# A GNN layer with its edges sorted on the chip: the turned one-hot matrices are made from slots that are read back along the partitions

## What was changed

A sorted chunk's slot numbers and weight parts are now put side by side (`lay`), turned once by PE, and stored to a table in HBM with the slots along the row. For each group SyncE reads four rows of it: the slot numbers, the same for all partitions, into `lo_wide`, and the weight parts into the last three partitions of `hotT`. VectorE makes the turned one-hot matrix itself by comparing `lo_wide` with the partition's number. PE's four transposes a group, ScalarE's copy of them and its placing of the weights are gone. The PSUM bank of the transposes becomes a second bank for the window sums; `hot32` has five buffers and `hotT` six. GpSimd waits for PE ahead of every second group only, for the group g - 5 in place of g - 6.

```diff
+        slot_table = nc.dram_tensor("slot_table", [1 + SPLITS, TABLE, SLOT], BF16).ap()
...
-        w_parts = sb("w_parts", [128, TABLE, SPLITS], BF16)
+        lay = sb("lay", [128, 1 + SPLITS, CMAX], BF16)
+        layT = sb("layT", [CMAX, 1 + SPLITS, SLOT], BF16)
...
-        hot = sb("hot", [128, HOT_RING, GT, 128], BF16)
-        hot32 = sb("hot32", [128, 4, GT, LO])
-        hotT = sb("hotT", [128, TURNED, GT * 128], BF16)
+        hot = sb("hot", [128, 3, GT, LO + 1], BF16)
+        hot32 = sb("hot32", [128, HOTS32, GT, LO])
+        lo_wide = sb("lo_wide", [128, AHEAD, GT * SLOT], BF16)
+        hotT = sb("hotT", [128, AHEAD, GT * SLOT], BF16)
...
-        turn_ps = ps("turn_ps", [128, 512])
-        hotT_ps = turn_ps[:, 0:256].bitcast(BF16)
-        restT_ps = turn_ps[0:V * WIN, 256:320].bitcast(BF16)
         flat_ps = [t[:].rearrange("p v c -> p (v c)") for t in sort_ps]
+        layT_ps = [t[0:CMAX, 0:256].bitcast(BF16).rearrange("p (v s) -> p v s", v=1 + SPLITS) for t in flat_ps]
+        restT_ps = [t[0:V * WIN, 256:320].bitcast(BF16) for t in flat_ps]
...
-        seg_ps = ps("seg_ps", [128, 512])
-        y_banks = [e_ps[1], turn_ps, pre_ps[0], e_ps[0], turn_ps, pre_ps[0]]
+        seg_ps = [ps(f"seg_ps{i}", [128, 512]) for i in range(2)]
...
+        def seg_bank(m):
+            return seg_ps[m % 2 if m < TIGHT else 0]
...
+            by_tile = slot_table.rearrange("v t s -> t v s")
+            def store_slots(k):
+                n = FULL[k]
+                sp.wait_ge(layT_ready, k + 1)
+                t0 = nc.values_load_multi_w_load_instructions(
+                    queue_i[0:1, k:k + 1], engines=(ENG.SP,), min_val=0, max_val=EP * COL0[k] // SLOT,
+                    skip_runtime_bounds_check_because="no more full tiles than edges / 128")[1][0] if k else 0
+                where = bass.ds(t0, n) if k else slice(0, n)
+                sp.dma_start(by_tile[where], layT[0:n]).then_inc(lay_stored[k % 2], 16)
+                sp.wait_ge(lay_stored[k % 2], 16 * (k // 2 + 1))
+                if k == CHUNKS - 1:
+                    sp.dma_start(by_tile[FLUSH:TILES], layT[n:n + WIN]).then_inc(lay_stored[1 - k % 2], 16)
+                    sp.wait_ge(lay_stored[1 - k % 2], 16 * ((k - 1) // 2 + 2))
+            for g in range(GROUPS):
+                if g == 0 or chunk_of(g) != chunk_of(g - 1):
+                    store_slots(chunk_of(g))
+                if g >= AHEAD:
+                    sp.wait_ge(*first_done(g - AHEAD))
+                    sp.wait_ge(hotT_ready, g - AHEAD + 1)
+                slots = slot_table[:, GT * g:GT * g + GT, :].rearrange("v t s -> v (t s)")
+                sp.dma_start(lo_wide[:, g % AHEAD, :], slots[0:1].to_broadcast([128, GT * SLOT])).then_inc(slots_in[g % AHEAD], 16)
+                sp.dma_start(hotT[LO:128, g % AHEAD, :], slots[1:1 + SPLITS]).then_inc(slots_in[g % AHEAD], 16)
...
+                if k:
+                    act.wait_ge(layT_ps_ready, k)
+                A.activation(lay[:, 1, 0:c], bank[:, 0, 0:c], ACT.Copy)
+                if k < CHUNKS - 1:
+                    A.activation(rest[:], bank[:, :, n:n + WIN], ACT.Copy).then_inc(rest_ready, 1)
+                act.wait_ge(w_split, k + 1)
+                A.activation(lay[:, 0, 0:c], lo_i[:, 0:c], ACT.Copy)
+                A.activation(lay[:, 2:4, 0:c], w_rest[:, 1:3, 0:c], ACT.Copy).then_inc(w_parted, 1)
+            def turn_lay(k):
+                act.wait_ge(layT_ps_ready, k + 1)
+                if k:
+                    act.wait_ge(lay_stored[(k - 1) % 2], 16 * ((k - 1) // 2 + 1))
+                A.activation(layT[0:laid(k)], layT_ps[k % 2][0:laid(k)], ACT.Copy).then_inc(layT_ready, 1)
+            def turn_rest(k):
+                act.wait_ge(restT_ps_ready, k)
+                A.activation(restT[:], restT_ps[(k - 1) % 2], ACT.Copy).then_inc(restT_ready, 1)
...
-            def place_weights(g):
+            def convert(g):
                 act.wait_ge(hot_ready, g + 1)
-                if g == 0 or chunk_of(g) != chunk_of(g - 1):
-                    act.wait_ge(w_parted, chunk_of(g) + 1)
-                A.activation(hot[:, g % HOT_RING, :, LO:128], w_parts[:, GT * g:GT * g + GT, :], ACT.Copy).then_inc(w_placed, 1)
-            def convert(g):
-                if g >= 4:
-                    act.wait_ge(*seg_done(g - 4))
-                A.activation(hot32[:, g % 4], hot[:, g % HOT_RING, :, 0:LO], ACT.Copy).then_inc(hot32_ready, 1)
-            def turned(g):
-                act.wait_ge(*turn_done(g))
-                if g >= TURNED:
-                    act.wait_ge(*first_done(g - TURNED))
-                if g in CARRY_AT:
-                    A.activation(restT[:], restT_ps, ACT.Copy).then_inc(restT_ready, 1)
-                A.activation(hotT[:, g % TURNED, :], hotT_ps, ACT.Copy).then_inc(hotT_ready, 1)
+                if g >= HOTS32:
+                    act.wait_ge(*seg_done(g - HOTS32))
+                A.activation(hot32[:, g % HOTS32], hot[:, g % 3, :, 0:LO], ACT.Copy).then_inc(hot32_ready, 1)
...
+                if m >= 1:
+                    convert(m - 1)
                 silu1(m)
                 if 2 <= m <= TIGHT:
                     silu2(m - 2)
                 if m == TIGHT:
                     silu2(m - 1)
-                if TIGHT < m < GROUPS - 2:
-                    turned(m + 2)
-                if TIGHT < m < GROUPS - 3:
-                    place_weights(m + 3)
-                convert(m)
+                for name, k, i in TENSOR.get(m, ()):
+                    if name == CARRY:
+                        turn_rest(k)
+                    elif name == LAY:
+                        turn_lay(k)
...
-                if g >= RING:
-                    pool.wait_ge(*first_done(g - RING))
+                if g >= RING and g % 2 == 0:
+                    pool.wait_ge(*first_done(g + 1 - RING))
...
+                elif name == LAY:
+                    pe.wait_ge(w_parted, k + 1)
+                    if k:
+                        pe.wait_ge(restT_ready, k)
+                    for v in range(1 + SPLITS):
+                        last = nc.tensor.transpose(layT_ps[k % 2][0:laid(k), v, :], lay[:, v, 0:laid(k)], ident_b[:])
+                    last.then_inc(layT_ps_ready, 1)
+                elif name == CARRY:
+                    pe.wait_ge(rest_ready, k)
+                    pe.wait_ge(layT_ready, k)
+                    nc.tensor.transpose(restT_ps[(k - 1) % 2], rest[:].rearrange("p v b -> p (v b)"), ident_b[:]).then_inc(restT_ps_ready, 1)
...
+                if m >= TIGHT:
                     pe.wait_ge(agg_added, m * GT)
+                elif m >= 2:
+                    pe.wait_ge(agg_added, (m - 1) * GT)
                 for j in range(GT):
-                    last = mm(seg_ps[:, j * LO:(j + 1) * LO], e2[:, m % 2, j * HID:(j + 1) * HID],
-                              hot32[:, m % 4, j, :], True, True)
+                    last = mm(seg_bank(m)[:, j * LO:(j + 1) * LO], e2[:, m % 2, j * HID:(j + 1) * HID],
+                              hot32[:, m % HOTS32, j, :], True, True)
...
-            def turn(g):
-                pe.wait_ge(w_placed, g + 1)
-                if g >= 1:
-                    pe.wait_ge(hotT_ready, g)
-                for j in range(GT):
-                    last = nc.tensor.transpose(hotT_ps[:, j * 128:(j + 1) * 128], hot[:, g % HOT_RING, j, :], ident_b[:])
-                if g in CARRY_AT:
-                    pe.wait_ge(rest_ready, CARRY_AT[g])
-                    last = nc.tensor.transpose(restT_ps, rest[:].rearrange("p v b -> p (v b)"), ident_b[:])
-                return last
...
-                if m + 2 < GROUPS:
-                    last = turn(m + 2)
-                    if m > TIGHT:
-                        last.then_inc(hotT_ps_ready, 1)
+                    last = second_layer(m - 2)
...
-                    if n - SORTS in SIGNALLED:
-                        dve.wait_ge(sort_mm, SIGNALLED.index(n - SORTS) + 1)
-                    else:
-                        dve.wait_ge(step_ready, SORT_STEP[n - SORTS] + 2)
+                    dve.wait_ge(sort_mm, n - SORTS + 1)
...
             def one_hots(g):
-                if g >= HOT_RING:
-                    dve.wait_ge(*turn_done(g - HOT_RING))
-                    dve.wait_ge(hot32_ready, g - HOT_RING + 1)
-                D.tensor_tensor(pairs(hot[:, g % HOT_RING]),
-                                iota1_b[:].rearrange("p (a b) -> p a b", b=2).unsqueeze(1).to_broadcast([128, GT, 64, 2]),
-                                lo2[:, GT * g:GT * g + GT, :].unsqueeze(2).to_broadcast([128, GT, 64, 2]),
+                if g >= 3:
+                    dve.wait_ge(hot32_ready, g - 2)
+                D.tensor_tensor(pairs(hot[:, g % 3]),
+                                iota1_b[:].rearrange("p (a b) -> p a b", b=2)[:, 0:63].unsqueeze(1).to_broadcast([128, GT, 63, 2]),
+                                lo2[:, GT * g:GT * g + GT, :].unsqueeze(2).to_broadcast([128, GT, 63, 2]),
```

(128 more changed lines are left out.)

## The computation

```python
edge_in = jnp.concatenate([h[row], h[col], dist], axis=1)    # h: 3125 x 64; 53125 edges; dist is edge_weight1
e = jax.nn.silu(edge_in @ eW1 + eb1)                         # eW1: 129 x 128
e = jax.nn.silu(e @ eW2 + eb2)
agg = jax.ops.segment_sum(e, row, num_segments=h.shape[0])   # row is src, unsorted for the kernel
node_in = jnp.concatenate([h, agg], axis=1)
out = jax.nn.silu(node_in @ nW1 + nb1) @ nW2 + nb2
x = _layernorm(x + out, axis=-1)
```

## Baseline

| what | value |
|---|---|
| median of three runs | 665.73 us (664.05 to 668.45) |
| the profiled execution | 665.53 us, its span 663.7 us |
| granted TensorE clock, mean | 0.969 |
| PE busy | 592.9 us (89%) |
| VectorE (DVE) busy | 480.4 us (72%) |
| GpSimd (POOL) busy | 459.6 us (69%) |
| ScalarE (ACT) busy | 307.5 us (46%) |
| chain that ended last | POOL 49%, DVE 20%, issue 17%, PE 9%, DMA 3% |
| ScalarE's copy of the turned matrix (L538) | 110 times, 596 ns each |
| ScalarE's placing of the weights (L525) | 110 times, 228 ns each |

### One profiled run, no edit

How to read it: one execution, slowest core, us unless ns; L and a number is a source line. 1 busy time by engine, 2 the same in 40 slices (tenths; PEclk the granted TensorE clock), 3 DMA queues, 4 the chain that set the end, 5 groups by cost and what they waited for, 6 DMA issues and landing times.

```text
span 663.7 us, 15562 instructions
## 1 busy us (share of the span) xinstructions
PE 592.9 (89%) x4815; PEld 469.2 (71%) x4815; DVE 480.4 (72%) x1582; ACT 307.5 (46%) x707; POOL 459.6 (69%) x459
## 2 busy tenths in 40 slices
PE   5887899978989999998999899999998898889995
PEld 3455677856778887777777677777777777768774
DVE  5988999999998899979786977689644423223255
ACT  6532634443545454544444444444445444545555
POOL 2017777778677777777777777777777777777730
PEclk9898989979999999998999999989999999999997
DMA  4301111111111111111111111111111111118621
GB/s 110 102 8 49 49 53 48 50 45 44 37 53 51 48 53 49 49 53 48 49 48 54 46 51 48 49 50 49 52 53 53 53 53 52 52 54 46 59 34 50
DMA packets 17077, 34.15 MB, mean 51 GB/s; under 512 B 8118, under 2 KB 9335, under 8 KB 17000
## 3 DMA queue, kind: packets, MB, share of 16 engines
q0 software_dynamic: 14080, 28.86, 17.9%
q1 hardware_dynamic: 2478, 3.36, 1.9%
q10 hardware_dynamic: 442, 0.93, 0.5%
HBM read 30.67 MB, written 2.40 MB: 50 GB/s over the span
## 4 chain that ended last, share of the span: by engine, by line
POOL 49%; DVE 20%; issue 17%; PE 9%; DMA 3%; DVEq 1%; ACTq 0%; POOLq 0%
POOL q_rows L661 49%; DVE load_hot L1126 5%; PE pre_ps L669 3%; PE e_ps L669 2%; DMA q_rows<-q_table,q_index 2%; PE sort_ps L669 2%; DVE agg L1187 1%; DVE row_hot L1122 1%; DVE col_hot L1121 1%; PE seg_ps L669 1%; DVE count L987 1%; DVE place L1022 1%; DVE slot L1027 1%; DVE hot L1172 1%; DMA x_sb<-in_x_dram 1%
## 5 line engine op out<-in xcount | busy, mean ns | idle before, releaser
L661 POOL DMA_INDIRECT q_rows<-q_table,q_index x440 | 456.1, 1036 | 178.1 <-issue 131.4
L1187 DVE TENSOR_TENSOR agg<-agg,seg_ps 128x125 f32 x416 | 93.6, 281 | 120.2 <-PE seg_ps L669 117.5
L538 ACT ACTIVATE hotT<-turn_ps 128x512 bf16<-128x512 bf16 x110 | 65.6, 596 | 245.4 <-PE seg_ps L669 238.9
L669 PE MATMUL pre_ps<-hotT,p_table 128*128 128x128 bf16 x1320 | 156.7, 223 | 0.1
L669 PE MATMUL pre_ps<-ident_f,q_rows 128*128 128x128 f32 x440 | 125.6, 285 | 27.2 <-DMA q_rows<-q_table,q_index 26.1
L669 PE MATMUL seg_ps<-hot,e 128*128 128x125 f32 x880 | 125.3, 287 | 15.2 <-DVE agg L1187 15.1
L669 PEld LDWEIGHTS pre_ps<-hotT,p_table 128*128 x1320 | 121.9, 98 | 23.0 <-issue 1.6
L669 PE MATMUL e_ps<-w_sb,h 128*128 128x128 f32 x880 | 130.0, 292 | 0.0
L669 PEld LDWEIGHTS e_ps<-w_sb,h 128*128 128x128 f32 x880 | 108.7, 194 | 25.4 <-issue 25.4
L669 PEld LDWEIGHTS seg_ps<-hot,e 128*128 128x128 f32 x880 | 109.9, 196 | 17.9 <-issue 17.3
L1126 DVE TENSOR_TENSOR load_hot<-col_hot,load 125x600 bf16<-125x600 bf16 (+9 forms) x296 | 109.9, 433 | 0.0
(11 more groups left out here) (184 smaller groups left out, 475.9 us busy)
## 6 DMA issues: line engine op xcount, KB each, us to landing
q_rows<-q_table,q_index POOLq DMA_INDIRECT x440, 2.5
q_table<-q_in_sb SPq DMA_DIRECT2D x1, 784.0 KB
x_sb<-in_x_dram ACTq DMA_DIRECT2D x1, 700.0 KB
q_table<-q_in_sb SPq DMA_DIRECT2D x1, 616.0 KB
out_dram<-x_sb SPq DMA_DIRECT2D x1, 364.0 KB
out_dram<-x_sb SPq DMA_DIRECT2D x1, 224.0 KB
w_in<-in_edge_weight_dram SPq DMA_DIRECT2D x1, 185.9 KB
dst_i<-in_dst_dram SPq DMA_DIRECT2D x1, 185.9 KB
```

Source lines behind the costliest of these rows:

```text
L538: A.activation(hotT[:, g % TURNED, :], hotT_ps, ACT.Copy).then_inc(hotT_ready, 1)
L661: P.indirect_dma_start(q_rows[:, g % RING, j, :], None, q_table, bass.IndirectOffsetOnAxis(ap=q_index[:, GT * g + j:GT * g + j + 1], axis= ...
L669: return nc.tensor.matmul(o, lhsT, rhs, start=start, stop=stop, **kw)
L1187: D.tensor_tensor(o, o, seg_ps[:, j * LO:(j + 1) * LO], ALU.add).then_inc(agg_added, 1)
```

## Expected

The prediction took GpSimd's stream of 440 gathers to bound the kernel. From 665.7 us it added 2 us stall and 1 us longer calls, less 1 us tail: 668 us, range 661 to 677 with 8 chances in 10.

## On the chip

The kernel needs nearly the same time, 0.41% more.

The changed kernel takes 668.29 us (median of 34 runs, 664.52 to 671.77), the kernel before 665.39 us (34 runs, 661.88 to 668.71). The ratio is 1.0041, with a 95% interval of 1.0028 to 1.0054: 0.4% slower, 2.9 us. The profiled execution of the changed kernel has a span of 666.5 us against 663.7 us.

The account below looks back on a forecast made before the run.

Parts of the forecast that it names:

- What bounds the kernel: Where the change acts, GpSimd's stream of 440 gathers sets the time, 45.8 to 638.1 us; faster PE or ScalarE cannot shorten it.
- The main cause of the loss: Early stretch, until about 175 us: VectorE's added comparisons, less work moved out, stall GpSimd's stream by net +2 us.
- the second bank of window sums: Early stretch: the second sum bank frees a little, counted inside the net +2 us of stall, with no size of its own.
- The price of a comparison: VectorE, early stretch: estimated 0.25 us each, at most 0.42 us; some 20 groups add 5 us.
- The subtraction: VectorE, early stretch: later places of the one-hots and window sums take about 2.4 us out.
- The stricter wait on every second group: GpSimd's wait for PE in the gather stream, counted inside the net +2 us of stall, with no size of its own.
- Longer calls of GpSimd, +1 us: GpSimd's gathers: calls are longer where VectorE is busy, so 27 us more VectorE work adds about 1 us.
- The tail, -1 us: After the last gather call: the tail loses a transpose and a copy, -1 us.
- The way to the other side: Early stretch held by PE, ScalarE and VectorE coupling, comes free; GpSimd's calls shorten: 657 us; faster by over 1% 0.13.

## Afterwards

### Why the prediction was right, and which of its terms were not

The forecast was 668 us with a range of 661 to 677, most likely within 1%; measured were 668.29 us, 0.4% slower than before (665.39 us).

**What bounds the kernel: right.** The forecast said that GpSimd's stream of 440 gathers sets the time and that savings on PE and ScalarE would bring nothing. (It put a group of four gathers at 5.3 us on average; 592.3 us over 110 groups are 5.4.) The changed kernel works 8.0 us less on PE (584.9 against 592.9 us) and 64.9 us less on ScalarE (242.6 against 307.5 us) and is slower. (PE's busy time fell far less than the 43.3 us of the transposes that went; the new turning of the slots adds some 8 us, and others of its products took longer each, those of the second layer 304 ns against 292 ns.) With VectorE's new comparison left out for 15 early groups, and all the savings kept, it was at 0.9984 of the kernel before (0.9958 to 1.0011).

The Trainium skill, Perfetto Trace Analysis, section What "DMA-bound" means, names as one kind of bound an issuing engine whose sequencer track is solid with DMA slices. The trace agrees, with one step for the reader: GpSimd's track shows only 69% busy, and it is solid only when the 0.30 us of issue ahead of nearly every call (131.7 us in all) are added: 453.0 + 131.7 = 584.7 of the stream's 594.2 us.

**The main cause of the loss: the mechanism right, its size too small.** The main cause is that VectorE's new comparison delays the row list of the fourth chunk, in the one stretch where VectorE has no time to spare, and GpSimd's stream stands still for it. From the first list to this one VectorE took 136.56 us after and 132.58 us before, 3.98 us more, and GpSimd's wait grew from 3.66 to 7.90 us. With the comparison left out for 15 early groups, the interval was 132.37 us and the kernel 3.5 us faster (663.32 us) than two variants of the changed kernel that kept these comparisons and were timed beside it (666.82 us with GpSimd's old wait, 666.75 us with the slot numbers brought to one partition). With 20 such comparisons added early to the kernel before, the interval grew by 3.20 us and the time by 3.05 us (1.0045); with 76 added late, the time did not grow (0.9987).

The forecast had the stretch and the engine right, but not the wait: it said that inside the stream GpSimd waits for PE only 1.8 us and that the rest is calls and issue. It left out the 3.66 us in which GpSimd already stood still for the fourth chunk's list. This is the wait that the change lengthened.

The forecast gave this term +2 us: 20 x 0.25 us for the comparisons, less 2.4 us for work that moves out of the stretch, less a little for the second bank of window sums. The price of a comparison was nearly right: mostly it moves the next instruction by 0.26 us, and the 21 between the two lists take 5.81 us. The subtraction was too large: all other instructions and waits of VectorE together take 1.83 us less, which leaves the 3.98 us. That is about what the work moved out is worth by itself, three one-hots at 0.33 us and one group's window sums at 0.8 us, 1.8 us in all. No gain of the second bank shows: from 90 to 180 us PE waited 11.9 us for VectorE's window sums, where it had waited 9.3 us. No run takes the bank back alone.

**The stricter wait on every second group: wrongly counted into the loss.** In the changed kernel GpSimd waits for PE ahead of every second group only, for a later group than before; the forecast had this wait inside its +2 us. With the old wait put back the changed kernel was at 1.0046 (1.0030 to 1.0062), against 1.0041 with the new one. Ahead of a wait for a list that comes later anyway, a shorter or longer wait for PE changes only where GpSimd stands.

**Longer calls of GpSimd, +1 us: wrong.** The forecast read from two windows that calls are longer where VectorE is busier, and took the one for the cause of the other. With 20 us of late VectorE work added to the kernel before, a call took 1028 ns on average; in the kernel before it took 1036 ns, in the changed one 1030 ns. The two windows (70 to 150 us and 450 to 550 us) differ in more than VectorE's share. The size did not follow from the windows either: 0.08 us a call for 0.43 more of VectorE's share gives, for 27 us spread over 592 us, 3.7 us over 440 calls and not 1.

The Trainium skill, GPSIMD Engine Reference, section Specifications, says that GpSimd shares its SBUF interfaces with VectorE and that instructions of VectorE in a two-port mode, or with two SBUF inputs, contend with it. For the 125 x 512 bf16 comparison the runs here show no such cost on the gathers; whether it ran in such a mode no run here shows.

**The tail, -1 us: wrong, it is 0.** From the last call to the end it was 25.6 us before and 25.7 us after.

So the sum came out near the truth in part by luck. The +1 for longer calls and the -1 for the tail were both wrong and cancel. The delay was put at +2 us; between the two lists it is 4.0 us, and of these the timed runs show 2.9 us at the end. In the profiles the stream behind the fourth list lasts 460.3 us before (638.1 - 177.79) and 458.2 us after. It lay between 456.1 and 460.3 us in all the profiles of this study, with no order that follows the edits, so what shortened it is open.

**A cause that the forecast did not name: TensorE's granted clock.** Its mean over an execution was lower in the changed kernel, 0.944 (median of 36 executions) against 0.966 in 27 of the kernel before. It is not the main cause. The kernel before with 20 early comparisons lost its 3.05 us at 0.970, and the changed kernel with 15 comparisons left out lost nothing at 0.950. Two variants of the changed kernel that differ most in it, 0.942 with the old wait and 0.961 with the slot numbers on one partition, took 666.82 and 666.75 us. Within each kernel, though, executions at a lower clock tend to be longer, so a small share of the loss, or of what differs between kernels, is not excluded.

**The way to the other side** (the early stretch held by the coupling of the engines, and free once the turned one-hots leave PE and ScalarE, 657 us) did not come: the stretch was held by VectorE's own work (76.89 of 80 us from 70 to 150 us before, 76.63 after), and it got longer, 136.56 us from list to list against 132.58 us.

### What to carry to other kernels

When one engine's stream is at its floor, look for the moments at which it stands still, and ask of any added work only whether it stands ahead of what releases the stream there: here 20 early comparisons cost 3.05 us and 76 late ones nothing. Moving work from engines with time to spare onto one that is full for only a part of the kernel should leave that part out, or the added work should be placed behind its last deadline; no run here did this to the changed kernel with its result kept. Measure such a delay from one release to the next, not by the length of the wait, since the wait also changes with how soon the waiting engine arrives: with 76 late comparisons it was 5.46 us against 3.66 us, at the same interval and with no loss.

### What the runs showed of the hardware that was not expected

In the changed kernel one GpSimd call takes 4.44 us, with all others below 2.8 us. The timeline of GpSimd:

```profile
69.58 0.97 POOL L678 DMA_INDIRECT q_rows<-q_table,q_index  x1 [0.31 <-issue]
70.86 4.44 POOL L678 DMA_INDIRECT q_rows<-q_table,q_index  x1 [0.30 <-issue]
75.60 1.17 POOL L678 DMA_INDIRECT q_rows<-q_table,q_index  x1 [0.31 <-issue]
```

It comes about 24 us behind the first call, and with 4.44 or 4.45 us at the same place in all three variants of the changed kernel, also where the transfers of slot numbers were cut down; in the kernel before and its two variants the longest call of all took 2.60 us. It can hardly cost anything, since GpSimd waits several us for the fourth list later on. Its cause was not looked for.

TensorE's granted clock was lower in the late stretch of the changed kernel: 0.93 from 450 to 550 us where it was 1.00 before, with PE busy 92.64 and 93.49 us of 100. The two levels are 1.2 and 2.4 GHz, so 0.93 means that most of the window ran at the upper one. In the changed kernel with GpSimd's old wait the same window had 0.97. In this window the changed kernel's GpSimd calls were no longer than before (0.965 us against 0.979 us), so no loss of time shows in this window.
